# Two graph layers: the first 27 groups of edges collected into two dense tables on the chip

## The chip, the cores and the metric

The kernel runs on one core of a Trainium2 chip. The metric is the device time of that core in microseconds (us). One program computes everything from the inputs to the output; there is no other launch.

## The reference

Two graph layers run over the same 100,000 edges. There are 6250 nodes with 512 float32 features each. The edges are sorted by `dst`, and `dst` is drawn as 6250 times the square of a uniform number, so small values of `dst` are far more frequent than large ones: 100,000 edges times the root of dst/6250 lie below a given `dst`. `src` is random.

```python
support = x @ weight
out0 = segment_sum(edge_weight[:, None] * support[dst], src)   # layer 0: row = src, col = dst
x1 = layernorm(x + out0 + bias)
agg = segment_sum(x1[src], dst)                                # layer 1
deg = segment_sum(ones, dst)
h = agg / maximum(deg, 1)[:, None]
x2 = layernorm(x1 + relu(x1 @ W_self.T + h @ W_neigh.T + b))
```

Layer 0 reads rows by `dst` (sorted) and adds into rows by `src` (random). Layer 1 reads rows by `src` (random) and adds into rows by `dst` (sorted).

## The kernel before, in words

The nodes are padded to 49 blocks of 128 rows (`BLOCKS`). The edges are padded to 784 chunks of 128 (`CHUNKS`), and four chunks are a group (`GROUPS` = 196). The instructions of each engine stand in a fixed order; the engines are coupled by semaphores alone.

**Opening.** DVE turns the index tables into float32 tables (L681 to L753), finds for each group the first node of its window of 128 rows and sends it through two small arrays in HBM and back (`base_dram`, `wide_dram`). Two flags come out, `any_wide` and `any_late`; each engine reads the first before its main loop (`general`), and where it is not zero a slow general path is taken. Meanwhile SP and ACT fill the four arrays `acc0` to `acc3` in HBM, 12.5 MB each: `acc0` with x, `acc1` with the bias, the others with zeros.

**Layer 0.** The rows x @ weight ("support") stay on the chip in `sup`. Six of their 49 blocks are computed in the opening, the others (`support`, L947 on PE, evicted by ACT at L521) one after every third group. For each group PE spreads the `src` of its edges (L960, L962), DVE compares (L759, L765, L772, L777, L780), PE combines the two matrices (L973), ACT and DVE cut the window of 128 support rows (L534, L788), and PE multiplies (L981: one product 128x128 by 128x512 per chunk, which the profile shows as two float32 instructions). ACT evicts the chunk's 128 messages into one of eight buffers (L546; L540 evicts the combined matrix), and POOL adds them to `acc` in HBM with an indirect DMA (L436), chunk k into `acc[k % 4]`, after the last one of the same array has landed. The first chunks use fewer of the arrays (`FIRST`), since these are still being filled. SP reloads x for the `support` products one block at a time (L383).

**Between the layers.** For each of the 49 blocks SP loads the block of the four arrays (L405, ring of 4), DVE adds them with three additions (L832) and computes the moments (L813, L816, L820, L822), ACT normalizes (L579) and stores x1, PE transposes it (L1021) and multiplies it with W_neigh (L1029), and ACT evicts and stores the product z (L588, L595, L597). A ring slot is loaded again once its sum is done (`acc_sum`). Since the aggregation is linear, layer 1 gathers rows of z.

**Layer 1.** POOL first clears `agg` (L466), which shares its memory with `sup`, and then gathers the rows of z by `src` with one indirect DMA per chunk (L480, ring of four groups). DVE builds the selection matrix of a group (`select`, L872) and ACT makes a bf16 copy of it for the counts (L639). PE sums each chunk into its window: for the first chunk of each group as two fp32r products, of a high part cut by ACT (`cut`, L632) and a low part left by DVE (`leave`, L879), which stand on L1095; for the other three as float32 products (L1069, two instructions each). L1074 counts. DVE adds the window to two blocks of `agg` under a mask (`add`, L890, L892); the window's block is read into a register first (`value_load`). A block b whose edges are all in is finished after group `end_of(b)`: PE transposes x1 (L1048), adds the bias (L1056) and multiplies it with W_self (L1058), DVE joins the parts (`final`), and ACT normalizes and stores. SP loads x1 for it (L413).

## Time and profile before

| what | value |
|---|---|
| median of 3 runs | 2953.43 us (2951.39 to 2966.16) |
| the profiled execution, its own time | 2962.65 us |
| its span, first to last instruction | 2959.2 us |
| busy share of the span | PE 80%, DVE 57%, ACT 38%, POOL 69% |
| mean granted clock of TensorE | 0.927 of full speed |

The page cuts the span in 40 slices of 74 us. A digit is the busy share of a slice in tenths:

```
PE   6268888888888788777777499877788888999997
DVE  5034555455554555555555387456566666777775
ACT  2024444444444444444444355322222222233332
POOL 0157788888778887888888800377777777777773
PEclk9579999999999999998989999699999999999998
GB/s 346 375 201 142 148 144 146 145 146 147 143 147 142 140 139 148 139 141 141 138 140 137 199 404 405 237 207 211 216 212 217 219 223 224 226 235 234 239 239 145
```

Slices 1 to 3 are the opening (HBM traffic at 346 to 375 GB/s), 4 to 22 layer 0, 23 to 25 the part between the layers (404 GB/s), 26 to 40 layer 1. No engine is full over the whole span; each stage has to be read by itself.

### The profile page before, as it was taken

How to read it: one execution, taken by the hardware profiler on the slowest of the kernel's cores; microseconds unless marked ns; L12 is line 12 of the kernel's file. 1: busy time of each engine (PE TensorE's matmuls, PEld its weight loads, DVE VectorE, ACT ScalarE, POOL GpSimd, SP SyncE). 2: the span in 40 equal slices, each digit the busy share in tenths (PEclk: the TensorE clock that was granted, in tenths of full speed). 3: DMA queues.
4: the chain of work that ended last, by engine and by line, in shares of the span. 5: the costliest groups of instructions: out<-in, count | busy, mean ns of one | idle time of the engine just before them, and what ended most of it. 6: DMA issues, size and time to landing. Idle time of an engine off the chain costs nothing.

```text
span 2959.2 us, 33940 instructions
## 1 busy us (share of the span) xinstructions
PE 2375.4 (80%) x8673; PEld 1200.1 (41%) x8673; DVE 1681.0 (57%) x5107; ACT 1130.1 (38%) x1962; POOL 2048.7 (69%) x1576
## 2 busy tenths in 40 slices
PE   6268888888888788777777499877788888999997
PEld 3134444444444444444333244333343444444443
DVE  5034555455554555555555387456566666777775
ACT  2024444444444444444444355322222222233332
POOL 0157788888778887888888800377777777777773
PEclk9579999999999998989999699999999999999998
DMA  9999999999999999999999999777777777777784
GB/s 346 375 201 142 148 144 146 145 146 147 143 147 142 140 139 148 139 141 141 138 140 137 199 404 405 237 207 211 216 212 217 219 223 224 226 235 234 239 239 145
DMA packets 267647, 586.59 MB, mean 198 GB/s; under 512 B 32593, under 2 KB 32722, under 8 KB 267446
## 3 DMA queue, kind: packets, MB, share of 16 engines
q0 software_dynamic: 175616, 411.14, 75.6%
q1 hardware_dynamic: 62838, 118.91, 11.1%
q10 hardware_dynamic: 28992, 54.27, 5.0%
q8 instruction: 75, 1.23, 0.2%
q14 instruction: 126, 1.03, 0.1%
HBM read 300.56 MB, written 296.49 MB: 202 GB/s over the span
## 4 chain that ended last, share of the span: by engine, by line
DMA 49%; PE 20%; POOL 16%; issue 8%; DVE 2%; ACT 1%; POOLq 0%; DVEq 0%; ACTq 0%; SPq 0%
DMA acc<-room 44%; POOL room L480 10%; PE bank L1069 7%; POOL acc L436 6%; PE bank L1029 6%; DMA room<-z_dram,idx_all 5%; PE bank L1058 3%; PE bank L1095 2%; PE bank L1021 1%; DVE low L879 1%; ACT high L632 1%; PE bank L1056 0%; ACT room L620 0%; PE bank L1048 0%; DVE stats L813 0%
## 5 line engine op out<-in xcount | busy, mean ns | idle before, releaser
L436 POOL DMA_INDIRECT acc<-room x784 | 1236.7, 1577 | 437.0 <-DMA acc<-room 157.9
L480 POOL DMA_INDIRECT room<-z_dram,idx_all x784 | 789.8, 1007 | 430.6 <-issue 413.2
L981 PE MATMUL bank<-room 128*128 128x512 f32 x1568 | 835.8, 653 | 98.1 <-ACT room L546 97.2
L546 ACT ACTIVATE room<-bank 128x512 f32<-128x512 f32 x784 | 467.3, 596 | 851.3 <-DMA acc<-room 803.1
L788 DVE SCALAR_TENSOR_TENSOR room<-agg,in_hi,room 128x512 f32<-128x512 f32 x196 | 147.9, 755 | 800.9 <-ACT room L534 799.2
L1069 PE MATMUL bank<-room,sel 128*128 128x512 f32 x1176 | 567.5, 617 | 1.6 <-DMA room<-z_dram,idx_all 1.0
L973 PE MATMUL bank<-room 128*128 128x128 f32 x1568 | 245.4, 306 | 272.7 <-issue 267.6
L981 PEld LDWEIGHTS bank<-room 128*128 128x128 f32 x1568 | 286.3, 207 | 338.2 <-issue 173.5
L973 PEld LDWEIGHTS bank<-room 128*128 128x128 f32 x1568 | 217.5, 212 | 412.7 <-issue 412.7
L632 ACT CAST high<-room 128x512 fp32r<-128x512 f32 x196 | 121.1, 618 | 653.2 <-DMA room<-z_dram,idx_all 599.1
L1069 PEld LDWEIGHTS bank<-room,sel 128*128 128x128 f32 x1176 | 229.0, 197 | 230.8 <-issue 158.1
L765 DVE TENSOR_SCALAR room<-bank,room 128x128 f32<-128x128 f32 x784 | 267.0, 404 | 6.5 <-PE bank L962 6.3
L879 DVE TENSOR_TENSOR low<-room,high 128x512 fp32r<-128x512 f32 x196 | 135.5, 691 | 232.7 <-ACT high L632 232.5
L772 DVE SCALAR_TENSOR_TENSOR room<-bank,room,tri 128x128 f32<-128x128 f32 x784 | 227.0, 347 | 0.0
L1095 PE MATMUL bank<-high,sel 128*128 128x512 f32 x196 | 116.3, 593 | 117.4 <-DVE low L879 72.8
L1058 PE MATMUL bank<-room 128*128 128x512 f32 x392 | 201.9, 640 | 0.0
L947 PE MATMUL bank<-w_a,room 128*128 128x512 f32 x392 | 181.2, 608 | 13.0 <-DMA w_a<-in_w 13.0
L1029 PE MATMUL bank<-w_a,room 128*128 128x512 f32 x392 | 178.2, 598 | 0.0
L534 ACT ACTIVATE room<-agg,in_lo 128x512 f32 x196 | 141.4, 722 | 51.2 <-issue 23.1
L639 ACT CAST room<-sel 128x512 bf16<-128x512 f32 x196 | 120.2, 613 | 85.9 <-DVE sel L872 67.7
L892 DVE SCALAR_TENSOR_TENSOR agg<-bank,in_lo,agg 128x512 f32 x196 | 145.7, 743 | 0.0
L892 DVE SCALAR_TENSOR_TENSOR agg<-bank,in_hi,agg 128x512 f32 x196 | 145.4, 742 | 0.0
(110 smaller groups left out, 2172.2 us busy)
## 6 DMA issues: line engine op xcount, KB each, us to landing
room<-acc SPq DMA_DIRECT2D x196, 256.0 KB, 9.5
acc<-agg SPq DMA_DIRECT2D x3, 12800.0 KB, 90.2
acc<-in_x ACTq DMA_DIRECT2D x1, 12544.0 KB, 72.7
acc<-room POOLq DMA_INDIRECT x784, 5.8
x_dram<-room ACTq DMA_DIRECT2D x49, 256.0 KB, 5.6
z_dram<-room ACTq DMA_DIRECT2D x49, 256.0 KB, 5.5
room<-x_dram SPq DMA_DIRECT2D x49, 256.0 KB, 4.0
room<-z_dram,idx_all POOLq DMA_INDIRECT x784, 3.8
```

The lines of the kernel that those rows point to most:

```text
L436: nc.gpsimd.indirect_dma_start(acc_tensors[acc_of(k)], bass.IndirectOffsetOnAxis(to_all[:, k:k + 1].bitcast(U32), axis=0), msg[:, k % MSG, ...
L480: nc.gpsimd.indirect_dma_start(gathered[:, slot, :], None, z_dram, bass.IndirectOffsetOnAxis(idx_all[:, k:k + 1].bitcast(U32), axis=0),).t ...
L546: nc.scalar.activation(msg[:, k % MSG, :], psum_msg[k % GROUP][:], ACT.Copy).then_inc(msg_ready, 1)
L765: last_op = nc.vector.tensor_scalar(same[:, q, c, :], psum_src[:, c * P:(c + 1) * P], src_f[:, col:col + 1], wgt[:, col:col + 1], ALU.is_e ...
L772: last_op = nc.vector.scalar_tensor_tensor(scratch[:, c, :], psum_src[:, c * P:(c + 1) * P], src_f[:, col:col + 1], tri[:], ALU.is_equal, ...
L892: last = nc.vector.scalar_tensor_tensor(row_of(agg, at), psum_sum[q][:], m, row_of(agg, at), ALU.mult, ALU.add)
L947: last = nc.tensor.matmul(psum_of(s)[:], xt_in_t[:, s % XT, k, :], w_a[:, k, :], start=k == 0, stop=k == KT - 1)
L973: last = nc.tensor.matmul(psum_mix[q][:, c * P:(c + 1) * P], near[:, q, c, :], same[:, q, c, :], start=True, stop=True)
L981: nc.tensor.matmul(psum_msg[c][:], mix[:, q, c * P:(c + 1) * P], win[:, q, :], start=True, stop=True).then_inc(msg_summed, 1)
L1029: last = nc.tensor.matmul(psum_y[i % 2][:], x1_t[:, i % 2, k, :], w_a[:, k, :], start=k == 0, stop=k == KT - 1)
L1058: last = nc.tensor.matmul(psum_y[b % 2][:], x_t[:, b % 2, k, :], w_s[:, k, :], start=False, stop=k == KT - 1)
L1069: nc.tensor.matmul(psum_sum[q][:], sel[:, q, c, :].bitcast(F32), gathered[:, slots + c, :], start=c == 0, stop=c == GROUP - 1)
```

## The change

`HEAVY` = 27 groups (108 chunks, `HC`) leave both loops, which then run over 169 groups (`LIGHT`, 676 chunks, `MSGS`).

1. **Collecting (opening).** POOL clears two tables, `counts` and `weights`, 49 blocks of 128x128 each, in memory of `sup`. For each chunk DVE makes a row mask (128x128: which `src % 128`) and a column mask (128x196: which block of `src` and which of four neighbouring `dst`, `SPAN`), ACT multiplies the column mask by the edge weights, PE multiplies the masks (128x128 by 128x392), and DVE adds the product into both tables at the chunk's first `dst`, which it reads into a register. All this stands before the first group of layer 0 on DVE, ACT and PE.
2. **Checks.** A chunk whose `dst` span 4 or more, or reach 128, sets the flag `any_wide`.
3. **Layer 0.** All four arrays are used from the first chunk on. After groups that carry no `support`, PE takes one of 63 `step`s: once the degrees, 13 times four transposes of `weights`, 49 times one product with `sup` block 0; ACT evicts each and stores the 49 products to `first_dram` (256 KB each). SP stores `counts` to `count_dram` (3.1 MB).
4. **Between the layers.** `first_dram` is a fifth array to load and add (four additions in place in the ring slot), and a slot is loaded again only when its block has been normalized.
5. **Layer 1.** 49 products `heavy(h)` of `counts` with z are accumulated in one bank of PSUM, two behind each of the first 25 groups; SP loads z (ring of 2) and `counts` (7 blocks at a time, one buffer). DVE adds the sum to `agg` block 0. `end_of(b)` is at least 55 + 3b.
6. **No split.** `cut` and `leave` go, and all four chunks are float32 products.

```diff
+HEAVY = 27
+SPAN = 4
...
@@ sync
+            with sp.If(wide == 0):
+                sp.wait_ge(hit_added, HC)
+                sp.dma_start(count_dram, tables[:, 0:BLOCKS * P]).then_inc(count_stored, 16)
...
                 if i >= ROOM:
-                    sp.wait_ge(acc_sum, i - ROOM + 1)
+                    sp.wait_ge(n0.normed, i - ROOM + 1)
...
+                sp.dma_start(accs[:, q, ACCS * D:(ACCS + 1) * D], first_dram[i * P:(i + 1) * P, :]).then_inc(accs_in[q], 16)
...
+                for h in range(BLOCKS):
+                    if h % 7 == 0:
+                        if h:
+                            sp.wait_ge(heavy_summed, h)
+                        sp.dma_start(count_in.rearrange("p a n -> p (a n)"), count_dram[:, h * P:(h + 7) * P]).then_inc(count_in_ready, 16)
+                    if h >= 2:
+                        sp.wait_ge(heavy_summed, h - 1)
+                    sp.dma_start(z_in[:, h % 2, :], z_dram[h * P:(h + 1) * P, :]).then_inc(z_in_ready[h % 2], 16)
@@ gpsimd
+            nc.gpsimd.memset(tables, 0.0).then_inc(tables_zero, 1)
-                for k in range(CHUNKS):
+                for k in range(MSGS):
...
-                for k in range(CHUNKS):
-                    G, c = k // GROUP, k % GROUP
+                for k in range(HC, CHUNKS):
+                    g, c = k // GROUP - HEAVY, k % GROUP
@@ scalar
+            def weigh(h):
+                act.wait_ge(hit_ready, h + 1)
+                for c in range(GROUP):
+                    k = h * GROUP + c
+                    nc.scalar.activation(hit_col[:, h % SEL, c, BLOCKS * SPAN:], hit_col[:, h % SEL, c, 0:BLOCKS * SPAN], ACT.Copy,
+                                         scale=wgt[:, k:k + 1]).then_inc(hit_weighted, 1)
...
+                if kind == "product":
+                    act.wait_ge(first_summed, n + 1)
+                    if n >= 2:
+                        act.wait_ge(first_stored[n % 2], 16 * (n // 2))
+                    nc.scalar.activation(first_out[:, n % 2, :], psum_sup[:], ACT.Copy).then_inc(first_ready, 1)
+                    act.wait_ge(first_ready, n + 1)
+                    act.dma_start(first_dram[n * P:(n + 1) * P, :], first_out[:, n % 2, :]).then_inc(first_stored[n % 2], 16)
@@ vector
+            def hits(h):
+                q = h % SEL
+                if h >= SEL:
+                    dve.wait_ge(hit_summed, (h - SEL + 1) * GROUP)
+                nc.vector.tensor_tensor(hit_row[:, q, :, :], ...128x512..., ALU.is_equal)
+                nc.vector.tensor_tensor(hit_col[:, q, :, 0:BLOCKS * SPAN], ...128x784..., ALU.is_equal).then_inc(hit_ready, 1)
+            def collect(h):
+                for c in range(GROUP):
+                    k = h * GROUP + c
+                    d = dve.value_load(first_i[0:1, k:k + 1], min_val=0, max_val=P - 1)
+                    dve.wait_ge(hit_summed, k + 1)
+                    if k:
+                        dve.wait_ge(hit_added, k)
+                    at = table_at(d, 2)
+                    nc.vector.tensor_tensor(at, psum_hit[c][:, 0:2 * BLOCKS * SPAN].rearrange("p (h n) -> p h n", n=SPAN), at,
+                                            ALU.add).then_inc(hit_added, 1)
...
+                for h in range(HEAVY):
+                    hits(h)
+                    if h:
+                        collect(h - 1)
+                collect(HEAVY - 1)
+                for g in range(LIGHT):
+                    match(g)
+                    win_high(g)
+                    if g == 0:
+                        nc.vector.tensor_reduce(count_sum, counts.rearrange("p h n -> p n h"), AX.X, ALU.add).then_inc(count_summed, 1)
...
-                for k in range(1, ACCS):
-                    a = accs[:, q, 0:D] if k == 1 else y0[:, q, :]
-                    ins = nc.vector.tensor_tensor(y0[:, q, :], a, accs[:, q, k * D:(k + 1) * D], ALU.add)
+                for k in range(1, ACCS + 1):
+                    ins = nc.vector.tensor_tensor(y0[:, q, :], y0[:, q, :], accs[:, q, k * D:(k + 1) * D], ALU.add)
@@ tensor
+            def hit(h, c):
+                k = h * GROUP + c
+                pe.wait_ge(hit_weighted, k + 1)
+                if h:
+                    pe.wait_ge(hit_added, k - GROUP + 1)
+                nc.tensor.matmul(psum_hit[c][:, 0:2 * BLOCKS * SPAN], hit_row[:, h % SEL, c, :], hit_col[:, h % SEL, c, :],
+                                 start=True, stop=True).then_inc(hit_summed, 1)
...
-                    for c in range(SPLIT):
-                        pe.wait_ge(low_ready, G * SPLIT + c + 1)
-                        for k, half in enumerate((high, low)):
-                            nc.tensor.matmul(psum_sum[q][:], sel[:, q, c, :], half[:, q, c, :], start=c + k == 0, stop=False)
-                    for c in range(SPLIT, GROUP):
+                    for c in range(GROUP):
...
+                    for h in range(2 * g, min(BLOCKS, 2 * g + 2)):
+                        heavy(h)
```

## Rows read from the trace of the kernel before

**Rows 1.** The page, chain that ended last, share of the span by engine and line
```profile
DMA 49%; PE 20%; POOL 16%; issue 8%; DVE 2%; ACT 1%; POOLq 0%; DVEq 0%; ACTq 0%; SPq 0%
```

**Rows 2.** Windows: stretch, length; per engine busy us (instructions); PE clock, DMA share, GB/s
```profile
80.00:180.00 100.00, 39.57 (x83) 16.55 (x84) 12.11 (x48) 12.47 (x21) 23.69 (x16) 0.55 1.04 349
250.00:1140.00 890.00, 742.33 (x3027) 390.31 (x3028) 459.98 (x1823) 420.09 (x719) 719.98 (x455) 0.95 1.03 144
1200.00:1670.00 470.00, 345.23 (x1440) 183.30 (x1440) 240.72 (x953) 217.21 (x367) 389.59 (x250) 0.91 1.04 140
1700.00:1850.00 150.00, 150.00 (x461) 73.65 (x460) 120.09 (x267) 83.84 (x153) 1.03 (x1) 1.00 1.05 404
2700.00:2920.00 220.00, 212.38 (x723) 104.70 (x722) 169.45 (x391) 73.87 (x135) 169.91 (x165) 1.00 0.80 240
```

**Rows 3.** Line L436 (scatters): duration ns min/median/max, first and last start
```profile
L436 POOL DMA_INDIRECT acc<-room x784: 1542/1547/2072, 79.3 to 1673.5; - x196
```

**Rows 4.** DMA issues of 250 to 1140 us: count, KB each, median us to landing
```profile
room<-in_xt SPq DMA_DIRECT2D x32, 256.0 KB, 5.9
w_a<-in_w_neigh SPq DMA_DIRECT2D x1, 1024.0 KB, 11.3
```

**Rows 5.** Timeline of SP and POOL about one load of x: start, us, line [idle before]
```profile
571.86 0.33 SPq L383 DMA_DIRECT2D room<-in_xt  x1
...
575.39 1.54 POOL L436 DMA_INDIRECT acc<-room  x1 [0.30 <-issue]
578.34 1.55 POOL L436 DMA_INDIRECT acc<-room  x1 [1.40 <-ACT room L546]
```

**Rows 6.** Timeline of DVE in the opening, and of ACT at its first eviction of messages
```profile
17.50 0.97 DVE L722 TENSOR_TENSOR row_f<-row_f,agg 128x784 f32<-128x784 f32 x1
31.98 0.25 DVE L733 TENSOR_SCALAR blk_i<-agg 1x196 int32<-1x196 int32 x1 [10.93 <-DMA agg<-wide_dram]
37.69 0.69 DVE L759 TENSOR_TENSOR room<-col_f,row_f 128x512 f32<-128x512 f32 x1
...
48.55 0.60 ACT L546 ACTIVATE room<-bank 128x512 f32<-128x512 f32 x1 [1.11 <-PE bank L981]
```

**Rows 7.** Timeline of DVE in layer 1: a register load stands between these two
```profile
2215.61 0.69 DVE L879 TENSOR_TENSOR low<-room,high 128x512 fp32r<-128x512 f32 x1 [1.27 <-ACT high L632]
2216.42 0.22 DVE L890 SCALAR_TENSOR_TENSOR deg<-bank,in_lo,deg 128x1 f32 x1
```

**Rows 8.** The page, costliest groups: busy, mean ns of one, idle before
```profile
L534 ACT ACTIVATE room<-agg,in_lo 128x512 f32 x196 | 141.4, 722 | 51.2 <-issue 23.1
L892 DVE SCALAR_TENSOR_TENSOR agg<-bank,in_lo,agg 128x512 f32 x196 | 145.7, 743 | 0.0
```

**Rows 9.** Timeline of PE between the layers: two blocks one after the other
```profile
1784.39 0.60 PE L1021 MATMUL bank<-ident,room 128*128 128x128 f32 x4
1788.27 0.60 PE L1021 MATMUL bank<-ident,room 128*128 128x128 f32 x4
```

**Rows 10.** Timeline of PE in layer 1, one group
```profile
2216.45 0.47 PE L1095 MATMUL bank<-high,sel 128*128 128x512 f32 x1 [0.80 <-DVE low L879]
2216.99 2.74 PE L1069 MATMUL bank<-room,sel 128*128 128x512 f32 x6
2219.56 0.24 PE L1074 MATMUL bank<-ones_b,room 128*128 128x2 bf16 x4
```

**Rows 11.** DMA issues beside the stores between the layers (1700 to 1850 us)
```profile
room<-acc SPq DMA_DIRECT2D x152, 256.0 KB, 9.5
```

**Rows 12.** Line L480 (gathers), and one of them from the timeline of POOL
```profile
L480 POOL DMA_INDIRECT room<-z_dram,idx_all x784: 942/946/1821, 1893.1 to 2920.2; - x196
...
2213.23 0.95 POOL L480 DMA_INDIRECT room<-z_dram,idx_all  x1 [0.30 <-issue]
```

**Rows 13.** DMA issues of 1893 to 2920 us beside the gathers
```profile
room<-x_dram SPq DMA_DIRECT2D x46, 256.0 KB, 4.1
out<-room ACTq DMA_DIRECT2D x44, 256.0 KB, 3.9
```

More of the change, by code:

```diff
@@ L269, in gnn_two_layers @@
         added = sem("added")
+        z_in_ready = [sem(f"z_in_ready{q}") for q in range(2)]
+        count_in_ready = sem("count_in_ready")
+        heavy_summed = sem("heavy_summed")
+        heavy_added = sem("heavy_added")
         z_transposed = sem("z_transposed")
@@ L408, in _ @@
             all_stored(sp, n0, ROOM)
+            for q in range(2):
+                sp.wait_ge(z_stored[q], 16 * uses(q, 2, BLOCKS))
+            sp.wait_ge(late_ready, 1)
+            is_late = late(sp)
+            with sp.If(is_late == 0):
+                for h in range(BLOCKS):
[6 more added lines that the diff above has]
+                    sp.dma_start(z_in[:, h % 2, :], z_dram[h * P:(h + 1) * P, :]).then_inc(z_in_ready[h % 2], 16)
             for b in range(BLOCKS):
```

434 lines of the change are left out of this document (293 added, 141 removed).

## The prediction, made before the changed kernel was run

> **What bounds the kernel now.** I read the chain of waits first, then the slices of the page, then windows cut at the stages, then the line that paces each stage. The chain says that almost half of the span hangs on DMA and a fifth on PE and 16% on POOL [rows 1]; a stage at a time it is simpler.
>
> Layer 0 (until 1673.5 us [rows 3]) is paced by the scatters. Issuing one takes POOL 1.55 us, and 0.30 us lie before the next, so 1.85 us is the floor [rows 3, 5]. Measured are 1.88 us where nothing else moves (470 us for 250 scatters) and 1.96 us while x is reloaded (890 us for 455) [rows 2]. The timeline shows the difference being made [rows 5]: a load of 256 KB goes out at 571.86, and a scatter 6 us later starts 1.1 us late. The row blames ACT, but the eviction it names waits for the landing of the same earlier scatter. The windows give the price: (1.956 - 1.88) x 455 = 35 us for 32 loads and one four times as large [rows 4], 36 units, 0.96 us for each 256 KB.
>
> Between the layers the DMA moves 404 GB/s and PE is full as well [rows 2]: a block takes 3.88 us [rows 9], six transfers of 262,144 bytes at 405 GB/s.
>
> Layer 1 is paced by POOL's issuing: 0.95 + 0.30 = 1.25 us is the floor for a gather; 783 intervals took 1027.1 us [rows 12], 48 us more than 783 x 1.25 = 979. There were 49 loads and 49 stores beside them (90 of them in [rows 13]): 0.49 us each. PE is close behind late in the stage: 212 of 220 us busy [rows 2], where 165 gathers make 41 groups, so 5.15 busy in 5.33 us per group.
>
> The opening fills the arrays in HBM at 349 to 406 GB/s; only 16 instructions of POOL start between 80 and 180 us [rows 2]. It is cheap room for work on the other engines.
>
> **The change, part by part.**
>
> *Opening.* Before, the first compare of layer 0 starts at 37.7 us [rows 6]. Some ten small instructions of 0.25 us come ahead of the round trip through HBM and a few behind it; the rest falls into DVE's idle 10.9 us [rows 6]. I take 3 us: collecting starts at 41. POOL's clearing of the tables is over long before.
>
> One group of collecting on DVE: the row mask is L759's form, 0.69 us; the column mask has 784 elements, L722's 0.97 us [rows 6]; back to back the two take about 1.55. Then four additions of 392 elements out of PSUM. Scaling L892 (0.743 us for 512 elements) [rows 8] gives 0.6 us. Each has a register load ahead of it. The trace bounds that [rows 7]: from the start of one instruction over a register load to the start of the next, 0.81 us, though the first runs 0.69. So a load overlaps the instruction before it, but no step is shorter than 0.81 us. The first load hides under the column mask; a group is 1.55 + 3 x 0.81 + 0.6 = 4.6 us, 27 groups 124 us. With loads hidden entirely (0.65 a step) it would be 113. ACT's four scalings of 196 columns are 0.4 us each (L534's 0.72 scaled) [rows 8], no bound. PE's four products of 392 columns take 0.66 us each at the full clock (L1069: 2.57 us for three of 512 columns) [rows 10], but the clock granted in 80 to 180 us was 0.55, near 1.2 GHz [rows 2]: then 1.31 each, 5.25 us a group and 142 in all. I take 130, nearer to DVE's figure, since PE would be busier than in that window. Collecting ends at 171.
>
> From the first compare to the first eviction of messages are 10.9 us [rows 6]; the eviction's 0.6 on top, first scatter at 182.5. Behind the first group DVE sums 6272 elements (8 times L722, 7.5 us); of that about 2.5 are covered since DVE needs 5 us for a group and POOL 7.4. So 187.5. By then the arrays are filled (in the slices of the page it falls off in the third, and 16 scatters less share it).
>
> *Layer 0.* 675 intervals at 1.88 = 1269 us. Beside them: 37 loads of x and the large one, 41 units; 49 stores of 256 KB, a transfer not seen before in this stage, bounded by 0 and by the load's 0.96, of which I take 0.96 since it uses the same engines; the table of counts, 12 units, mostly gone before the scatters are up to speed, 6 us. Together 41 x 0.96 + 49 x 0.96 + 6 = 92 us. The steps on PE (0.86 us a product) and ACT (0.6 us) are hidden: PE was busy 83% with a `support` every third group [rows 2], and two steps add 1.7 us to 22.6. Last scatter at 187.5 + 1269 + 92 = 1549 against 1673.5: **-125 us**. The same sum with the old counts meets the old end within 5 us.
>
> The Trainium skill (DMA: Bandwidth & Descriptors, Queues, rings and completion order) says that a DMA engine takes turns between the queues it has work for, a whole packet at a time. By that rule a store delays the scatters as a load does, 47 us for 49. The sum above stands without it.
>
> *Between the layers.* Seven transfers instead of six per block: 7 x 262,144 / 405 GB/s = 4.53 us, +0.65, and 49 blocks +32 us. DVE's fourth addition (0.7 us) makes 4.2, below 4.53. PE's 3.88 no longer binds, which gives back some 4 us at the end; the ring costs about as much, since a slot now waits for the normalized block. Its worst is a rival. **+32 us**, from +28 to +60.
>
> *Layer 1.* 675 x 1.25 = 844 us, and beside the gathers 98 + 49 (z) + 12 (counts) = 159 units x 0.49 = 78: POOL needs 922. PE: the split first chunk cost 2216.99 - 2216.45 = 0.54 us, a float32 product costs 0.86, so +0.32 us per group [rows 10]. Late, 5.15 + 0.32 = 5.47 exceeds 5.33: +0.14 on some 50 groups, 7 us. In the first 25 groups PE needs 4 x 0.86 + 0.1 + 2 x 0.86 = 5.26 against POOL's 5.0 plus transfers. Six refills of the counts, one buffer and 4 us of landing [rows 13], come on top, half covered: 13 us. No block is finished there, so POOL's ring of four groups catches up afterwards. 942 against 1027: **-85 us**. The freed casts of ACT and subtractions of DVE were on no bound and give nothing.
>
> Sum: -125 + 32 - 85 = -178 us. The profiled execution took 2962.65 us, 9.2 us above the median of the runs; 2953.43 - 178 = **2775 us**.
>
> **Rivals.**
>
> *A. Collecting is twice as slow.* The additions go in runs of four numbers, one run per 128. No row shows that form. If a run costs DVE four times its elements, an addition takes 1.8 us and a group 1.55 + 4 x 1.8 = 8.75: 236 us, +106: 2881. For it: L892 and L722 are contiguous. Against it: nothing but that reads of broadcasts (L759) lose nothing. The Trainium skill (SBUF — State Buffer, Door 1: The DMA port swizzle) speaks of 16-byte lines, with a penalty for each access that crosses to a new one; a run is one such line, or parts of two. It would push the sum towards A.
>
> *B. The stores of layer 0 are free.* The 0.96 us may belong to `support` on ACT and PE, which comes with each load. Then -47: 2728. The timeline speaks against it [rows 5], as the late scatter follows the load.
>
> *C. The ring between the layers.* A slot is reloaded only after its block's norm, 5 us into the next sum; five issues take 2.6 us and a landing up to 9.5 [rows 11]. 17.1 us for three blocks is 5.7 a block: +57 over my figure, 2832. Against it: with fewer transfers queued a landing shortens.
>
> *D. No overlap.* Masks, weights, products and additions of a group one after the other at the low clock: 1.55 + 1.6 + 5.25 + 3.2 = 11.6 us, 313 in all, +183: 2958, no change. Two buffers of masks and four banks speak against it.
>
> *E. Slower.* Layer 1 turns on TensorE's clock. PE needs there 169 x 3.53 + 49 x 4.1 for the finished blocks (3.88 [rows 9] and a bias) + 49 x 0.86 = 840 us at full clock. All is eaten when that reaches 942 + 178 = 1120, a mean clock of 0.75. At 0.70 it is 1200 us: 3033. Such clocks occur where PE waits (80 to 180 us, [rows 2]); late in layer 1 it was 1.00, and the change makes PE busier.
>
> *F. The change doesn't do what it says.* A chunk of the 108 that spans four `dst` would send all to the general path, where each of 784 chunks is gathered and scattered one after the other: two issues and two landings of 4 us or so [rows 13], over 784 x 8 = 6300 us. The root law puts the 13,824th edge at `dst` 119 and the last chunk's span at 2.2, so I hold it for excluded but for 1%.
>
> **How the numbers follow.** Forecast 0.56, A 0.15, B 0.13, C 0.09, D 0.02, E 0.04, F 0.01. 0.5% (15 us) is about what a measurement of this kernel tells from no change. Faster: forecast, A, B, C, 0.93; same: D, 0.02; slower: E and F, 0.05. The range reaches down past B (2728, with loads fully hidden -17) and up to where most of A lies: 2710 to 2865.
>
> **What would show it.** Right: the first scatter at 175 to 190 us, collecting at 4.6 to 5.3 us a group, about 1.95 us per scatter while the stores run and 1.88 after, 4.5 to 4.7 us per block between the layers, gathers over some 940 us. Wrong: additions over 1 us long in the opening (A), no change of the scatters' pace when the stores end (B), DVE waiting with the traffic below 400 GB/s (C), a granted clock below 0.9 in layer 1 (E).

## The result, and the profile after

The changed kernel takes 2764.73 us (median of 4 runs, 2760.58 to 2768.46); the kernel before took 2955.09 us in the runs beside it (4 runs, 2951.39 to 2966.16). The ratio is 0.935, with a 95% interval of 0.933 to 0.937: 6.5% faster, 190 us by the medians, where the prediction had 178 us and 2775 us. The profiled executions differ by 200.4 us (spans of 2959.2 and 2758.8 us). Direction, size and range held. The sum did not hold term by term: the opening came out 30 us longer than forecast, the stores of layer 0 cost nothing where 47 us were set down, and the two cancelled in part; that the total came this close is partly luck.

The page of the changed kernel: busy time (us, share of the span), four rows of the slices (69 us each), and the chain by engine and by line.

```profile
PE 2340.2 (85%) x8168; PEld 1136.1 (41%) x8168; DVE 1541.7 (56%) x4578; ACT 966.1 (35%) x1748; POOL 1780.3 (65%) x1362
...
PE   6658898899898888877776599878999999999997
...
POOL 1006888888887888888888300165677777777772
PEclk9999999999999999999998799998999999999999
...
GB/s 343 400 156 131 169 164 168 165 169 161 166 164 162 164 146 140 141 148 136 141 140 136 325 397 403 277 259 225 239 233 223 225 225 227 229 235 235 231 232 104
...
PE 28%; DVE 7%; DMA 6%; issue 1%; ACT 1%; SPq 1%; DVEq 0%; ACTq 0%; POOLq 0%
PE bank L1305 18%; PE bank L1294 6%; DMA room<-first_dram 4%; DVE room L1034 2%; DMA room<-z_dram 2%; PE bank L1317 2%; DVE stats L1018 1%; SPq L506 1%; DVE room L1060 1%; DVE agg L1090 1%; DVE room L1063 1%; PE bank L1292 1%; PE bank L1284
```

Against [rows 1], PE now leads the chain, above all on L1305, the products of layer 1. The slices give the stages: the opening in 1 to 3, layer 0 in 4 to 22, the part between the layers in 23 to 26, layer 1 from 27 on. In slices 1 to 3 PE's clock is now at 0.9, where the window of 80 to 180 us had shown 0.55 [rows 2]; and PE is at 9 in slices 29 to 39.

The two lines that pace the layers (instruction, count, duration in ns as minimum, median and maximum, first and last start):

```profile
L553 POOL DMA_INDIRECT acc<-room x676: 1542/1547/2056, 217.3 to 1521.2; - x169
L597 POOL DMA_INDIRECT room<-z_dram,idx_all x676: 940/946/1484, 1776.9 to 2711.6; - x169
```

With [rows 3] and [rows 12] they give a table of the stages (us):

| stage | before | after | difference | forecast |
|---|---|---|---|---|
| up to the first scatter | 79.3 | 217.3 | +138.0 | +108.2 (187.5) |
| first to last scatter | 1594.2 | 1303.9 | -290.3 | -232.7 (1361.5) |
| last scatter to first gather | 219.6 | 255.7 | +36.1 | +32 |
| first to last gather | 1027.1 | 934.7 | -92.4 | -85 |
| last gather to the end | 39.0 | 47.2 | +8.2 | 0 |

The sum of the differences is -200.4, that of the forecasts -177.5. The scatters start 30 us later than forecast, and their stage is 58 us shorter.

Windows of the changed kernel (stretch, length; busy us and instructions of PE, PEld, DVE, ACT and POOL; PE's clock, DMA share, GB/s), to be read against [rows 2]:

```profile
54.00:63.00 9.00, 7.56 (x20) 2.83 (x18) 7.54 (x14) 3.01 (x8) 0.00 (x0) 1.00 1.05 409
80.00:120.00 40.00, 24.65 (x53) 8.17 (x53) 23.55 (x38) 9.90 (x27) 0.00 (x0) 0.96 1.05 405
120.00:158.00 38.00, 23.02 (x49) 7.53 (x49) 22.38 (x36) 9.03 (x24) 0.00 (x0) 0.96 1.02 379
217.00:1140.00 923.00, 821.69 (x3359) 438.33 (x3357) 486.78 (x1923) 465.20 (x823) 755.23 (x476) 0.95 1.04 160
1200.00:1500.00 300.00, 223.00 (x937) 116.50 (x934) 158.25 (x625) 139.77 (x238) 249.81 (x158) 0.93 1.03 138
1560.00:1740.00 180.00, 162.21 (x465) 73.74 (x464) 150.66 (x315) 83.75 (x156) 0.00 (x0) 0.99 1.05 399
1777.00:1950.00 173.00, 136.88 (x366) 58.84 (x367) 50.44 (x112) 13.75 (x23) 102.62 (x104) 0.88 0.75 246
2400.00:2700.00 300.00, 299.79 (x955) 137.90 (x955) 188.50 (x456) 66.04 (x124) 223.64 (x221) 1.00 0.78 233
```

Two rows say where work is still to be had. In 80 to 120 us none of these engines is busy for more than 25 of 40 us although collecting alone holds everything up. In 2400 to 2700 us PE is busy for 299.8 of 300 us, so late in layer 1 PE is the bound and no longer POOL.

### Reading the opening

DVE's first instructions before the change, and after it with POOL's beside them (start, duration in us):

```profile
1.44 0.23 DVE L683 CAST col_f<-agg 128x128 f32<-128x128 int32 x1
```

```profile
1.68 10.76 DVE L835 CAST col_f<-agg 128x128 f32<-128x128 int32 x1 [0.27 <-POOL agg L536]
...
1.60 10.75 POOL L537 MEMSET agg<- 128x12800 f32 x1
...
40.09 0.25 DVE L906 TENSOR_SCALAR blk_i<-agg 1x196 int32<-1x196 int32 x1 [7.31 <-DMA agg<-wide_dram]
```

The same cast of 128x128 takes 0.23 us before and 10.76 us after. It works on another part of the memory that the trace calls `agg`, and it ends when POOL's clearing of the tables ends. DVE is held for some 10.5 us; part is taken from its idle time before L906 (7.31 us, 10.93 in [rows 6]), and the first compare of collecting starts at 46.1 us and not at 41.

A group of collecting in an early stretch (54 to 58 us) and one in the stretch in which a group takes 6.2 us:

```profile
54.57 0.97 DVE L936 TENSOR_TENSOR agg<-room 128x784 f32<-128x784 f32 x1
55.45 0.56 DVE L949 TENSOR_TENSOR agg<-bank,agg 128x392 f32 x1
56.23 0.57 DVE L949 TENSOR_TENSOR agg<-bank,agg 128x392 f32 x1 [0.22 <-DVE agg L949]
57.06 0.56 DVE L949 TENSOR_TENSOR agg<-bank,agg 128x392 f32 x1 [0.26 <-PE bank L1165]
57.90 0.57 DVE L949 TENSOR_TENSOR agg<-bank,agg 128x392 f32 x1 [0.27 <-PE bank L1165]
...
103.19 0.97 DVE L936 TENSOR_TENSOR agg<-room 128x784 f32<-128x784 f32 x1
104.08 0.56 DVE L949 TENSOR_TENSOR agg<-bank,agg 128x392 f32 x1
105.29 0.61 DVE L949 TENSOR_TENSOR agg<-bank,agg 128x392 f32 x1 [0.65 <-DVE agg L949]
106.81 0.61 DVE L949 TENSOR_TENSOR agg<-bank,agg 128x392 f32 x1 [0.91 <-DVE agg L949]
108.35 0.57 DVE L949 TENSOR_TENSOR agg<-bank,agg 128x392 f32 x1 [0.93 <-DVE agg L949]
```

The additions are as long in both, about 0.6 us; what grows is the step from one to the next, from 0.83 to 1.53 us. The row names DVE's own L949 as the releaser, yet between the two stands only the register load of the next chunk's first `dst`. Groups are 4.4 us apart at 54 to 63 us and 4.4 to 4.8 after 160 us, and 6.1 to 6.6 us from 84 to 160 us. The traffic as a whole does not tell these stretches apart. At 54 to 63 us DMA moves 409 GB/s, from 80 to 158 us 405 and 379, and after 160 us nothing. What differs is where the data come from. Three of the arrays are filled out of SBUF (the page lists three transfers of 12,800 KB that land in 74.8 us), the fourth is x, copied from HBM to HBM. This copy lands at 71.9 us, and until then its packets make up half of the traffic (205 of 409 GB/s at 54 to 63 us). From then on all of it comes out of SBUF, the last of it until 158.8 us, and groups are 5.2 us apart at 73 us, 5.8 at 78 and 6.2 at 84 (4.8 and 5.0 at 63 and 68, shortly before it landed). Below, "quiet" is short for the stretches with groups of 4.4 us and "under the fill" for 84 to 160 us.

Then the step from collecting to the first message (timelines of DVE and PE):

```profile
199.41 10.61 DVE L999 TENSOR_REDUCE agg<-agg 128x128 f32<-128x6272 f32 x1
209.94 0.68 DVE L956 TENSOR_TENSOR room<-col_f,row_f 128x512 f32<-128x512 f32 x1
...
212.04 2.05 PE L1200 MATMUL bank<-room 128*128 128x128 f32 x8 [13.00 <-DVE room L962]
```

The sum of the counts (L999) stands on DVE between group 0 and group 1. PE combines the matrices of group 1 ahead of the first message of group 0, so it waits 13 us, and none of the 10.6 us is covered.

### The profile page after: what moved, and what is told of

It is laid out like the page before. It is cut to its first block and busy times, and to the rows that moved or that the text cites. A ratio compares the mean times of both kernels' runs of the same rounds, so it can differ in the third digit from the quotient of the medians.

```text
span 2758.8 us, 31881 instructions
## 1 busy us (share of the span) xinstructions
PE 2340.2 (85%) x8168; PEld 1136.1 (41%) x8168; DVE 1541.7 (56%) x4578; ACT 966.1 (35%) x1748; POOL 1780.3 (65%) x1362
## 5 line engine op out<-in xcount | busy, mean ns | idle before, releaser
L553 POOL DMA_INDIRECT acc<-room x676 | 1071.8, 1586 | 438.6 <-ACT room L699 233.7
L597 POOL DMA_INDIRECT room<-z_dram,idx_all x676 | 675.3, 999 | 487.8 <-issue 423.8
L1208 PE MATMUL bank<-room 128*128 128x512 f32 x1352 | 699.2, 641 | 7.4 <-ACT room L699 7.3
L1305 PE MATMUL bank<-room,sel 128*128 128x512 f32 x1352 | 626.9, 609 | 35.2 <-ACT room L793 24.8
L699 ACT ACTIVATE room<-bank 128x512 f32<-128x512 f32 x676 | 396.9, 595 | 546.4 <-DMA acc<-room 521.0
L1305 PEld LDWEIGHTS bank<-room,sel 128*128 128x128 f32 x1352 | 255.9, 195 | 337.3 <-issue 299.9
L1200 PE MATMUL bank<-room 128*128 128x128 f32 x1352 | 201.6, 296 | 195.5 <-issue 180.8
L1208 PEld LDWEIGHTS bank<-room 128*128 128x128 f32 x1352 | 245.8, 204 | 196.4 <-issue 146.3
L1200 PEld LDWEIGHTS bank<-room 128*128 128x128 f32 x1352 | 180.7, 203 | 301.5 <-issue 301.2
L962 DVE TENSOR_SCALAR room<-bank,room 128x128 f32<-128x128 f32 x676 | 230.0, 402 | 10.0 <-PE bank L1189 9.7
L1294 PE MATMUL bank<-room 128*128 128x512 f32 x392 | 196.7, 626 | 0.0
L1034 DVE TENSOR_TENSOR room<-room 128x512 f32<-128x512 f32 x196 | 135.5, 692 | 61.8 <-DMA room<-first_dram 56.8
L1165 PE MATMUL bank<-agg 128*128 128x392 f32 x216 | 97.7, 553 | 54.4 <-DVE agg L949 36.8
## 6 DMA issues: line engine op xcount, KB each, us to landing
acc<-agg SPq DMA_DIRECT2D x3, 12800.0 KB, 74.8
```

The lines of the kernel that those rows point to most:

```text
L553: nc.gpsimd.indirect_dma_start(acc_tensors[acc_of(k)], bass.IndirectOffsetOnAxis(to_all[:, HC + k:HC + k + 1].bitcast(U32), axis=0), msg[: ...
L597: nc.gpsimd.indirect_dma_start(gathered[:, slot, :], None, z_dram, bass.IndirectOffsetOnAxis(idx_all[:, k:k + 1].bitcast(U32), axis=0),).t ...
L699: nc.scalar.activation(msg[:, k % MSG, :], psum_msg[k % GROUP][:], ACT.Copy).then_inc(msg_ready, 1)
L962: last_op = nc.vector.tensor_scalar(same[:, q, c, :], psum_src[:, c * P:(c + 1) * P], src_f[:, col:col + 1], wgt[:, col:col + 1], ALU.is_e ...
L1034: ins = nc.vector.tensor_tensor(y0[:, q, :], y0[:, q, :], accs[:, q, k * D:(k + 1) * D], ALU.add)
L1200: last = nc.tensor.matmul(psum_mix[q][:, c * P:(c + 1) * P], near[:, q, c, :], same[:, q, c, :], start=True, stop=True)
```

## The experiments

Each leaves the rest of the changed kernel as it is. A time without a range is that of one run, to be held against 2764.73 us, or its span against 2758.8 us. Nine of the kernels below leave the scatters' own work as it was or change something that proved free; with the changed kernel itself their scatters take 1302.7 to 1315.5 us. So differences under some 10 us in the length of that stage say nothing.

### What paces collecting

The register load replaced by a constant. All additions then go to one place, so the values of the tables are wrong.

```diff
-                    d = dve.value_load(first_i[0:1, k:k + 1], min_val=0, max_val=P - 1)
+                    d = 0
```

> The additions of the collecting go to column 0 of each block instead of the chunk's first dst, so no register is loaded (tables, and with them both layers, are wrong). In the changed kernel a group of collecting took 4.4 us when HBM was quiet and 6.2 us while the accumulators were filled; 27 groups 147 us. Theory 1 (the register load sets the step: 0.83 us quiet, 1.5 us under the fill): a step is about 0.65 us in both, a group 4.1 us, 27 groups 112 us. Theory 2 (the fill slows DVE or PE itself, or the chain through ACT and PE sets the step): groups under the fill stay above 5.5 us, total above 135.

Span 2728.1 us, 30.7 less. The same stretch of DVE's timeline as above:

```profile
102.06 0.97 DVE L936 TENSOR_TENSOR agg<-room 128x784 f32<-128x784 f32 x1
102.94 2.57 DVE L949 TENSOR_TENSOR agg<-bank,agg 128x392 f32<-128x392 f32 x4
105.43 0.68 DVE L933 TENSOR_TENSOR agg<-col_f,room 128x512 f32<-128x512 f32 x1
```

The four additions stand back to back, and from the third group on every group takes 3.97 us, under the fill as in quiet (theory 1). The first scatter starts at 179.4 us, 37.9 earlier. So the register loads cost 0.5 us a group in quiet and 2.3 us under the fill, and the fill slows nothing else in the group, neither masks nor products nor additions. The expectation speaks of a quiet HBM; at 54 to 63 us it was not, as the 409 GB/s above show. The kernels that fill a fifth array out of SBUF until 193 us ("no stores" and "all of it left out" below) point to the source of the data as well: their collecting takes 156.5 and 155.7 us against 147.7.

The four loads of a group issued together, ahead of the masks of the next group:

```diff
+                    at_first = firsts(h - 1)
                     hits(h)
-                    if h:
-                        collect(h - 1)
+                    collect(h - 1, at_first)
```

> The four registers of a group of collecting are loaded together, ahead of the masks of the next group, instead of one ahead of each addition. Nothing else changes. e4 showed that without register loads a group takes 3.97 us both quiet and under the fill of the accumulators. Theory 1 (a load is a latency that overlaps what runs beside it, and four in a row overlap each other): near 4.0 to 4.5 us a group, the collecting some 110 to 120 us instead of 147. Theory 2 (each load holds the queue for its whole 0.8 us, or 1.5 under the fill, one after the other): 4 x 0.8 + 2.6 = 5.8 us quiet and 8 or more under the fill, the collecting 180 us or more.

2768.71 us: nothing gained, and neither theory fits. Two rows of DVE in that kernel, 90 to 94 us:

```profile
90.58 0.69 DVE L933 TENSOR_TENSOR agg<-col_f,room 128x512 f32<-128x512 f32 x1 [1.59 <-PE bank L1170]
...
92.88 0.57 DVE L953 TENSOR_TENSOR agg<-bank,agg 128x392 f32 x1 [0.22 <-DVE agg L953]
```

The additions are now 0.8 us apart even under the fill, but DVE stands still for 1.6 us ahead of each group. A group takes 6.1 us under the fill, much as before, and 5.4 in quiet, more than the 4.4 before; the first scatter starts at 229.2 us, 12 us later. The time of the loads does not vanish behind other DVE work by being asked for earlier; in this kernel the engine stands still where they stand. What would help is fewer loads, which was not tried.

### What stands between the opening and the first scatter

POOL clears the tables after DVE has sent its values on the round trip through HBM, and the counts are summed in seven parts behind groups 1 to 7 and the parts behind group 8 (the step with the degrees, which needs the sum, comes seventh instead of first):

```diff
+            pool.wait_ge(groups_known, 1)
             nc.gpsimd.memset(tables, 0.0).then_inc(tables_zero, 1)
...
-                    if g == 0:
-                        nc.vector.tensor_reduce(count_sum, counts.rearrange("p h n -> p n h"), AX.X, ALU.add).then_inc(count_summed, 1)
+                    if 1 <= g <= 7:
+                        nc.vector.tensor_reduce(count_part[:, g - 1, :], counts[:, 7 * g - 7:7 * g, :].rearrange("p h n -> p n h"),
+                                                AX.X, ALU.add).then_inc(count_parts, 1)
+                    if g == 8:
+                        dve.wait_ge(count_parts, 7)
+                        nc.vector.tensor_reduce(count_sum, count_part.rearrange("p h n -> p n h"), AX.X, ALU.add).then_inc(count_summed, 1)
```

> Two edits. (a) POOL clears the tables only after the groups are known, so beside DVE's wait for the round trip through HBM, not beside its first instructions. (b) The sum of the counts over 6272 elements, which held DVE for 10.6 us behind the first group, is cut into eight reductions behind groups 1 to 8. Theory 1 (POOL's write and DVE's casts can't run together: the casts of 0.2 us took 10.8; and the sum delays the first scatter in full): collecting starts at 37 to 39 us instead of 46.1, and from its end to the first scatter 13 us instead of 23.5; scatters start at 197 to 201 and all ends 16 to 20 us earlier. Theory 2 (DVE's first instructions waited for something else): (a) changes nothing, scatters start at 206.

2740.24 us (span 2738.4, 20.4 less). The clearing of POOL and a cast of DVE in this kernel:

```profile
13.56 10.77 POOL L541 MEMSET agg<- 128x12800 f32 x1 [11.91 <-DVE g_wide L870]
...
13.95 10.87 DVE L878 CAST dst_f<-agg 128x784 f32<-128x784 int32 x1
```

The hold moved with the clearing, to other casts (this one took 0.56 us before), which settles whose it is. It now lies over the round trip; collecting starts at 41.4 us, not at the 37 to 39 of theory 1, and the first scatter at 201.2, 16.1 us earlier: 4.7 from the place of the clearing, and nearly all the rest from the 10.6 us of the sum (from the end of collecting to the first scatter 12.7 us instead of 23.4).

### What the scatters pay for

Without the stores of the 49 products (and one transfer that fills their array with zeros instead, ahead of the loop); the products and ACT's evictions stay:

```diff
-                    act.dma_start(first_dram[n * P:(n + 1) * P, :], first_out[:, n % 2, :]).then_inc(first_stored[n % 2], 16)
```

> Leaves out the 49 stores of the step products in layer 0 (first_dram is filled with zeros in the opening instead, so layer 0 lacks the first groups' sums). Changed kernel: 675 scatter intervals took 1304 us (217.3 to 1521.2), 1.932 each, where 2.017 were predicted with 0.96 us for each store. Theory 1 (as predicted: a store takes scatter time, 0.96 us each): the scatters span 1304 - 47 = 1257 us. Theory 2 (a store costs nothing here, the forecast's term was wrong): 1304 us, within 8. The stage would begin at the same 217 us.

The scatters take 1306.4 us, against 1303.9: 49 stores cost nothing that this can show (theory 2), and 47 us would stand far outside the spread. The transfer with the zeros slows collecting, so that the first scatter starts at 226.4 us; it has landed by then.

Without the 37 loads of x beside the scatters (the later support blocks are then made from old blocks of x):

```diff
-            for s in range(2 * XT, BLOCKS):
-                sp.wait_ge(sup_done, s - XT + 1)
-                sp.dma_start(xt_in_t[:, s % XT, :, :], xt[:, s, :, :]).then_inc(xt_in[s % XT], 16)
```

> Leaves out the loads of x for the support blocks 12 to 48 (37 of 256 KB; the products read the old tiles, so most of layer 0 is of wrong rows). Products and evictions stay. Theory 1 (a load of 256 KB delays the scatters by about 0.96 us, by what it does to the DMA): the scatters' span falls from 1304 us by about 35 to 1269. Theory 2 (the loss beside each load comes from support on PE and ACT, which is still there): 1304, within 8.

1291.4 us, 12.5 less, or 0.34 us a load. Between the two theories, and by its length alone at the edge of what the stage's spread allows.

With one product for each support block in the loop in place of four (their values are wrong):

```diff
-                for k in range(KT):
+                parts = KT if s < EARLY else 1
+                for k in range(parts):
```

> Each support block after the sixth is one product of 128 x 512 instead of four (a quarter of the sum; wrong rows). Loads, evictions and stores stay. Theory 1 (the loads cost): the scatters' span stays at 1304 us, within 8. Theory 2 (PE's 3.5 us of support beside the steps hold up the messages): it falls by 20 to 40 us.

1314.0 us: no gain (theory 1). PE's share in a support block is not what delays a scatter.

The length of the stage holds two things: the pauses of POOL between scatters, and scatter instructions that themselves take longer than their 1.55 us. Windows of 300 to 1050 us part them (changed kernel; no stores; no loads; short support):

```profile
300.00:1050.00 750.00, 667.32 (x2709) 355.25 (x2708) 392.51 (x1550) 377.25 (x669) 612.39 (x387) 0.95 1.05 163
```

```profile
300.00:1050.00 750.00, 655.62 (x2701) 344.41 (x2700) 387.98 (x1536) 377.39 (x665) 603.16 (x386) 0.97 1.03 147
```

```profile
300.00:1050.00 750.00, 666.89 (x2744) 355.45 (x2742) 397.60 (x1570) 383.70 (x679) 624.29 (x393) 0.97 1.05 154
```

```profile
300.00:1050.00 750.00, 594.34 (x2484) 316.46 (x2483) 388.21 (x1536) 371.58 (x662) 612.69 (x384) 0.94 1.04 162
```

POOL's idle time beyond 0.30 us a scatter is 750 - 612.39 - 387 x 0.30 = 21.5 us in the changed kernel, 31.0 without stores, 7.8 without loads and 22.1 with short support. So the pauses go with the loads, and neither with the stores nor with PE's part in support. Of the 39 pauses over 0.35 us in the whole stage of the changed kernel, 22 end 5 to 8.5 us behind the issue of a load, as the one in [rows 5] does.

Loads and three quarters of support left out together:

> Leaves out the loads of x after the twelfth block and three of four products of each support block, in layer 0 (the values of support are wrong). Loads alone took 12.5 us away, short products alone nothing. Theory 1 (the slower pace of 1.93 to 1.94 us per scatter belongs to the loads and the work that comes with them): 1.88 us per scatter from the first to the last, 1270 us for the stage. Theory 2 (something else that the change added sets it): still 1.91 us and about 1290 us.

And on top of that without transposings, products and stores of the first block:

> As the kernel before this one, and in addition none of the 13 transposings and 49 products with the first support block is made, none is stored, and the array of them is filled with zeros in one transfer. Theory 1 (the steps on PE and ACT are what slows the first scatters): 1.87 to 1.88 us per scatter, 1268 us for the stage, where the kernel before this one still shows 1.91. Theory 2 (they cost nothing): the same pace as the kernel before this one, within 5 us over the stage.

The scatters of four of these (line numbers shift with the edits), in this order: no stores; no loads; no loads and short support; all of it left out:

```profile
L554 POOL DMA_INDIRECT acc<-room x676: 1542/1547/2068, 226.4 to 1532.8; - x169
```

```profile
L550 POOL DMA_INDIRECT acc<-room x676: 1542/1547/2073, 216.9 to 1508.3; - x169
```

```profile
L550 POOL DMA_INDIRECT acc<-room x676: 1542/1547/2061, 217.7 to 1499.2; - x169
```

```profile
L551 POOL DMA_INDIRECT acc<-room x676: 1542/1548/2070, 225.4 to 1509.2; - x169
```

The differences of the last two are 1281.5 and 1283.8 us. The steps cost nothing beside the scatters (theory 2 of that run). With loads and three quarters of support gone the pace is 1.90 us and not 1.88 (neither theory of the run before it fits: 1281.5 lies between 1270 and 1290), and with everything gone it stays there. So 1.90 us, 1283 us in all, is the pace when all this is left out. Of 421 intervals in 300 to 1100 us of the barest kernel 368 last 1.85 to 1.90 us; the others hold 19 us more than 1.85 us each, and 13 of these 19 us are the extra length of scatter instructions that themselves took longer than 1.6 us (the maximum is 2.07). The window of 470 us at 1.88 from which I had the pace was a low sample: in the same trace of the kernel before, the 349 intervals behind its last load of x (999 us) average 1.90.

The changed kernel takes 20 to 22 us more than these two. By the pauses they are the loads': over the whole stage the pauses of more than 0.35 us, each counted beyond 0.30, come to 27.9 to 44.1 us in the ten kernels that have the loads (the changed one, and nine of those here, the one with short support at 29.2 among them), and to 11.0 to 12.2 us in the three that do not. That is 0.4 to 0.9 us a load. What made "no loads" look like half a gain is the other part, the extra length of the scatter instructions, which goes from 15.9 to 34.8 us through all these kernels and was 29.1 there.

### What layer 1 pays for

Where the waits ended in 1770 to 2000 us of the changed kernel (us in total, times, longest):

```profile
POOL room L597 <- PE bank L1310: 41.2, 13, 8.9
PE bank L1317 <- DMA room<-z_dram: 30.6, 12, 6.8
...
PEld bank L1317 <- DMA room<-count_dram: 15.5, 3, 6.8
```

PE waits for blocks of z and for counts, and POOL in turn for PE to give back a ring slot. The first 104 gathers take 173.2 us, where the 104 of before took 132.2. A ring of four blocks for z (in the memory of `w_a`, free by then) and a second buffer for the counts, loaded three blocks ahead:

```diff
+                load_counts(0)
                 for h in range(BLOCKS):
-                    if h % 7 == 0:
...
-                    if h >= 2:
-                        sp.wait_ge(heavy_summed, h - 1)
-                    sp.dma_start(z_in[:, h % 2, :], z_dram[h * P:(h + 1) * P, :]).then_inc(z_in_ready[h % 2], 16)
+                    if h >= 4:
+                        sp.wait_ge(heavy_summed, h - 3)
+                    sp.dma_start(z_in[:, h % 4, :], z_dram[h * P:(h + 1) * P, :]).then_inc(z_in_ready[h % 4], 16)
+                    if h % 7 == 3 and h // 7 < 6:
+                        load_counts(h // 7 + 1)
```

> Layer 1: z for the heavy products comes through four buffers instead of two (in w_a, free by then), and the counts through two instead of one, loaded four products ahead. Changed kernel: the first 104 gather intervals took 173 us, before the change 132. Theory 1 (PE waits for the refills, 31 us of waits for z in that stretch): they take 145 to 155 us, total 15 to 25 us less. Theory 2 (the heavy products themselves and the DMA beside the gathers set it): above 165, total within 6 us of the changed kernel, ratio 0.935.

2726.39 us (4 runs, 2721.00 to 2735.81), ratio to the kernel before 0.921 (0.919 to 0.923). The first 104 gathers take 136.6 us, all gathers 894.2. That is 40 us off layer 1, of which 37 in the stretch of the products with z, more than the 18 to 28 us that theory 1 gave it. The two rings were not tried apart; the waits above are 30.6 us for z and 15.5 for the counts. For the price of these products themselves they are left out, with their loads (block 0 of layer 1's sum then lacks the first 27 groups):

```diff
-                    for h in range(2 * g, min(BLOCKS, 2 * g + 2)):
-                        heavy(h)
```

> Leaves out the 49 products of counts with z and their loads, so the first 27 groups are missing from layer 1's sum. Theory 1 (the extra work in the first 25 groups is mostly the wait for z and counts): the first 104 gathers take about as long as with the ring of four, 132 to 137 us, so that the products themselves cost nothing. Theory 2 (PE is full with them): about 130 us at 1.25 us a gather, clearly under the ring of four, and the gathers in all under 890 us.

Span 2706.2 us; the first 104 gathers take 130.8 us (1.26 each, the floor), all of them 882.9 (theory 2). So the products and their transfers cost 52 us of the 934.7; 41 of these are waiting that the deeper rings take away, and 11 stay.

The split of the first chunk put back, with ACT's cut and DVE's subtraction:

```diff
+                    pe.wait_ge(low_ready, g + 1)
+                    for k, half in enumerate((high, low)):
+                        nc.tensor.matmul(psum_sum[q][:], sel[:, q, 0, :], half[:, q, 0, :], start=k == 0, stop=False)
-                    for c in range(GROUP):
+                    for c in range(1, GROUP):
```

> The split of the first chunk comes back in the changed kernel: two fp32r products for a float32 one, with ACT's cast and DVE's subtraction. Theory 1 (the forecast: PE binds late in layer 1, 0.32 us a group more for the float32 product): the last 104 gather intervals fall from 146.2 us to 139 to 141, total 5 to 12 us less than the changed kernel, ratio 0.931 to 0.933. Theory 2 (PE is not the bound, or the wait for cast and subtraction costs as much): same within 4 us, or slower.

2751.56 us (4 runs, 2748.80 to 2753.87), ratio 0.930 (0.928 to 0.932): 13 us by the medians that the removal of the split had cost (theory 1). The last 104 gathers take 139.6 us instead of 146.2, and from the last gather to the end it is 38.9 us instead of 47.2, as before the change.

### All four edits together

> Four edits together: the tables are cleared after the first round trip of DVE's values has gone out, the sum of the counts is spread over eight groups, z and counts have a ring of four and two buffers, and the first chunk of each group is split again. Theory 1 (each shortens its own stage, nothing else is late next): 38 us for the ring, 13 us for the split, 20 to 24 us for the opening, so 2765 - 73 = 2692 us, and the first scatter at 201 us, the first 104 gathers in some 136 us, the last 104 in 139 to 140 us. Theory 2 (ring and split answer the same shortage of PE in the first 104 gathers): the split's 13 us are left only in the late part, 7 us, and the time is 2700 us or more. The two are close, so the last 104 gathers and the first 104 are read, not the total alone.

2700.78 us (5 runs, 2696.09 to 2707.24), ratio 0.912 (0.911 to 0.914): 8.8% faster than the kernel before and, by the two ratios, 2.4% faster than the changed one, the best of all. First scatter at 201.1 us, first 104 gathers 136.3 us, last 104 139.5, tail 39 us: each edit does its part in its place, as theory 1 has it. The waits of 1770 to 2000 us:

```profile
ACT high L805 <- DMA room<-z_dram,idx_all: 161.2, 43, 7.2
...
POOL room L609 <- issue: 49.6, 163, 0.3
```

No wait of POOL for PE is left, and its waits are its own gaps of 0.3 us. The total is 9 us above the 2692 of the sum, where theory 2 had put it, but not for its reason: ring and split are not two answers to one shortage in the first 104 gathers, as the split by itself takes these from 173.2 only to 171.7 us. All gathers take 895.7 us, no less than the 894.2 with the ring alone: what the split saves at the end is lost in the gathers between the first and the last 104 (619.9 against 611.4 us), and the split by itself shows the same, 619.1 against 615.3. Why these get longer was not tested.

## Why the prediction was right, and where it was not

**Start of collecting, 41 us: 46.1.** The step "POOL's clearing of the tables is over long before" failed. It was judged by when DVE would need the tables, and not by what POOL's instruction does to DVE while it runs: 10.5 us of hold, some 5 of them on the path.

**Collecting, 130 us: 147.7.** The mechanism held in quiet: a step of 0.83 us where 0.81 was read off [rows 7], groups of 4.4 us where 4.6 stood. PE was no bound; the clock of 0.55 that the upper end rested on was 0.96, with PE busy for 62% of 80 to 120 us where it had been for 40%. The term missed was the register load under the fill, 1.5 us a step. [Rows 7] come from layer 1, where no array is filled out of SBUF, and the working took a price from one stage into another.

**First scatter, 187.5: 217.3.** Of the 30 us 5 and 18 are these two; the other 7 lie between the end of collecting and the first scatter (23.4 us for 16.5). Some 6 of them are the sum of the counts, sized at 7.5 and taken as covered by a third, and measured at 10.6 and covered by nothing. Its size was scaled by elements from a contiguous addition (1.24 ns each; it took 1.69), and the cover was reckoned from DVE's slack in the steady loop, which does not exist while the loop fills.

**Scatters, 1361.5 us: 1303.9.** Here the largest term failed: 49 stores at 0.96 us, 47 us, cost nothing. Rival B had the effect, but not the reason: it gave the 0.96 us to `support` on ACT and PE, and the pauses stay when support is short and go when the loads go. So the step that failed is that a store costs what a load costs "since it uses the same engines"; why a load delays scatters and a store does not was not tested. The load was sized too high as well, since the 1.88 under it was too low: with 1.90 the windows of [rows 2] give (1.956 - 1.90) x 455 = 25 us for 36 units, 0.7 each, and in the changed kernel the loads cost some 21 us, not 39 for 41 units. The base was 14 us too small for the same reason. So -47 -18 +14, and -6 or so for the counts' table, which was gone by then, make -57 of the -58. The sign that was set for B does not decide here: the scatters stand 1.94 us apart in 217 to 1140 us and 1.90 in 1200 to 1500, but the loads end at 1051 us, not long after the stores (944). By the Trainium skill (DMA: Bandwidth & Descriptors, Queues, rings and completion order) each DMA engine takes turns between queues, a whole packet at a time. From this the working drew that a store delays the scatters as a load does; here 49 stores of 256 KB delayed them by nothing that shows, though DMA is shown as full in that stage. B's own total of 2728 did not come, since the opening's 30 us stood against it. (The lower end of the range has loads fully hidden at -17 under B; the sum's own term for them is 39 us.)

**Between the layers, +32: +36.** About 4.6 us a block where 4.53 was forecast, DMA at 399 GB/s. The timeline of two blocks:

```profile
1741.92 2.87 DVE L1034 TENSOR_TENSOR room<-room 128x512 f32<-128x512 f32 x4 [0.29 <-DMA room<-first_dram]
...
1746.54 2.87 DVE L1034 TENSOR_TENSOR room<-room 128x512 f32<-128x512 f32 x4 [0.46 <-DMA room<-first_dram]
```

DVE waits 0.3 to 0.5 us of each 4.6 for the fifth array. Rival C (5.7 us a block) fell, as landings got shorter, 5.5 and 6.6 us against 9.5 [rows 11].

**Layer 1, 942: 934.7, and a tail of +8.** Right in size, by a better reason for the late part than for the early one. Late, PE's 0.14 us a group became 0.26 (146.2 - 139.4 = 6.8 us over 26 groups), and its lag showed as 8 us behind the last gather, where the working had stopped at the gathers. Early, 13 us were set down for refills of the counts; measured are some 41 us of waiting, for z above all, where the working knew z and counts only as transfers beside POOL (30 us).

**Rival A** fell: an addition in runs of four is 0.56 to 0.62 us for 392 elements, the figure scaled from contiguous work. The penalty for crossing 16-byte lines that the Trainium skill (SBUF — State Buffer, Door 1: The DMA port swizzle) speaks of shows in none of the 108 additions. The sum of the counts may bear it out: its elements lie 512 bytes apart, and it took 1.69 ns for each, where a contiguous reduction (L857, 1024 elements in 1.22 us) took 1.19. **D** fell with groups of 4.4 to 6.6 us, not 11.6, and **F** as well, since the main loops ran. **E** fell, though the sign set for it, a clock below 0.9, did show: it was 0.88 in 1777 to 1950 us, where PE waits for z and counts (0.98 in the same stretch without these products). Late it was 1.00, and over all gathers 0.97, where E needed 0.75.

## What to carry to other kernels

A work item moved into a "cheap" stage must be priced by that stage's traffic, not by the stage where its row was read: the register loads were 0.5 us a group in quiet and 2.3 us under the fill. A price read from one kind of transfer (a load) is not yet the price of another (a store), even of the same size. A difference in the length of a stage that is within its spread can still be read, if the trace is parted into pauses and longer instructions. When a ring feeds an engine that others wait for, its depth belongs in the sum: two buffers for z instead of four, and one for the counts instead of two, cost 40 us here, more than the 11 us of the work they fed.

## What the runs showed of the hardware that I had not expected

- A clearing of 128x12800 by POOL (10.75 us) holds a small DVE instruction for its whole length: casts of 0.23 and 0.56 us became 10.76 and 10.87 us, at both places where the clearing stood.
- A register load on DVE is slowed (a step of 0.83 us becomes 1.5) while element work is not; issuing four together leaves 1.6 us of standstill. It is slow where all of some 400 GB/s come out of SBUF, and not at 54 to 63 us, where the same 409 GB/s are half a copy from HBM to HBM. No run was made for this alone.
- A load of 256 KB beside indirect scatters makes pauses of 0.4 to 0.9 us each.
- Stores of 256 KB beside indirect scatters that keep the DMA full cost nothing that shows (49 of them, 1303.9 against 1306.4 us without).
- A reduction over a strided axis took 1.69 ns an element (6272 in 10.61 us), against 1.24 for a contiguous addition of two tensors (0.97 us for 784) and 1.19 for a contiguous reduction.
